# Transposes of the probabilities: four in a row, or one behind each of four score matmuls

## What was changed

The scores of a group are issued matmul by matmul. In the loop over pairs of tiles, one 128x128 transpose is issued behind each of the first four of a group's six score matmuls, with the same operands and into the same bank as before. The wait for `pT_split`, and in the third group of a tile the one for `probs_ready`, moves with the first transpose from behind the sixth score matmul to behind the first. The score matmuls keep their order among themselves. The scores and transposes ahead of the loop, and the last two tiles of a head behind it, are issued as before.

```diff
--- before.py
+++ after.py
@@ -499,17 +499,30 @@
                                    wo_hi[:, wr, :], wo_lo[:, wr, :], d == 0, d == DC - 1)
                 mm.then_inc(proj_ready, 1)
 
-            def scores(g, unit2, s):
+            def scores(g, unit2, s, between=None):
 
                 if g % 2 == 0:
                     pe.wait_ge(logits_ready, unit2 + g // 2 + 1)
                 q = bass.ds(s * P, P) if not isinstance(s, int) else slice(s * P, (s + 1) * P)
+                ms = slice(g * BANK, (g + 1) * BANK)
+                n = 0
                 for k in range(DC):
-                    mm = three(bank(g), qT_hi[:, k, q], qT_lo[:, k, q],
-                               kT_hi[:, k, g * BANK:(g + 1) * BANK], kT_lo[:, k, g * BANK:(g + 1) * BANK],
-                               k == 0, k == DC - 1)
+                    for a, b in ((qT_hi, kT_hi), (qT_hi, kT_lo), (qT_lo, kT_hi)):
+                        mm = nc.tensor.matmul(bank(g), a[:, k, q], b[:, k, ms], start=(n == 0), stop=(n == 5))
+                        if between is not None:
+                            between(n)
+                        n += 1
                 if g % 2 == 1:
                     mm.then_inc(scores_ready, 1)
+
+            def probs_block(g, par, group, b):
+
+                if b == 0:
+                    pe.wait_ge(pT_split, group + 1)
+                mm = nc.tensor.transpose(pT_bank(g, False)[:, b * P:(b + 1) * P],
+                                         logits[:, par, g * BANK + b * P:g * BANK + (b + 1) * P], ident[:])
+                if b == 3:
+                    mm.then_inc(pT_ready, 1)
 
             def transpose_probs(g, par, group, last_tile=False):
 
@@ -560,14 +573,17 @@
                     i = 2 * pair
                     for k2 in range(2):
                         for g in range(GROUPS):
-                            scores(g, u2 + 2 * i + 2 * k2, i + k2)
                             group = g4 + 4 * i + (4 * k2 + g - 8)
-                            if g < 2:
-                                transpose_probs(g + 2, k2, group + 2)
-                            else:
-                                if g == 2:
+                            to, par = (g + 2, k2) if g < 2 else (g - 2, 1 - k2)
+
+                            def block(n):
+                                if n > 3:
+                                    return
+                                if g == 2 and n == 0:
                                     pe.wait_ge(probs_ready, ub + i + k2)
-                                transpose_probs(g - 2, 1 - k2, group + 2)
+                                probs_block(to, par, group + 2, n)
+
+                            scores(g, u2 + 2 * i + 2 * k2, i + k2, block)
                             if g == 0:
                                 pe.wait_ge(rows_added, ub + i + (k2 - 1))
                             weigh(g, k2, group)
```

## The program it belongs to

```python
q = (x @ Wq).reshape(h, n, d)
k = (x @ Wk).reshape(h, n, d)
v = (x @ Wv).reshape(h, n, d)
a = jnp.einsum('hnd,hmd->hnm', q, k) * scale
a = a + spatial_encoding + edge_encoding        # both are adj
mask = spatial_encoding == 0.0
a = jnp.where(mask, -1000000.0, a)
a = jax.nn.softmax(a, axis=-1)
a = jnp.where(mask, 0.0, a)
out = jnp.einsum('hnm,hmd->hnd', a, v)
out = out.transpose(1, 0, 2).reshape(n, h * d)
return out @ Wout
```

## The kernel as it stood

| what | value |
|---|---|
| median of 3 runs (lowest, highest) | 2109.63 us (2107.92, 2109.93) |
| span of the profiled execution | 2107.3 us |
| TensorE matmul busy | 2077.0 us, 99% |
| TensorE weight load busy | 1363.9 us, 65% |
| VectorE busy | 1195.5 us, 57% |
| ScalarE busy | 828.0 us, 39% |
| mean granted TensorE clock | 0.995 |
| chain that ended last | TensorE 97%, VectorE 2%, issue 1% |

### Profiler output for the unedited kernel

How to read it: one execution, slowest core, us unless ns; L and a number is a source line. 1 busy time by engine, 2 the same in 40 slices (tenths; PEclk the granted TensorE clock), 3 DMA queues, 4 the chain that set the end, 5 groups by cost and what they waited for, 6 DMA issues and landing times.

```text
span 2107.3 us, 40612 instructions
## 1 busy us (share of the span) xinstructions
PE 2077.0 (99%) x13521; PEld 1363.9 (65%) x13521; DVE 1195.5 (57%) x2358; ACT 828.0 (39%) x1270; POOL 131.6 (6%) x80
## 2 busy tenths in 40 slices
PE   7999999999999999999999999999999999998999
PEld 6566676667666676667666676667666676665666
DVE  7766655555555555555555555555545556666644
ACT  5433444344433444344433343344334343334322
POOL 1444200000000000000000000000000000011200
PEclk9999999999999999999999999999999999999999
DMA  6644202221222202221222202221222102222000
GB/s 209 236 163 171 108 24 100 80 80 45 80 80 80 84 21 100 80 80 45 80 80 81 83 21 98 80 80 45 80 80 89 71 26 94 80 80 81 11 10 21
DMA packets 37278, 170.21 MB, mean 81 GB/s; under 512 B 3444, under 2 KB 15750, under 8 KB 18822
## 3 DMA queue, kind: packets, MB, share of 16 engines
q1 hardware_dynamic: 37254, 169.90, 22.3%
HBM read 151.01 MB, written 18.87 MB: 81 GB/s over the span
## 4 chain that ended last, share of the span: by engine, by line
PE 97%; DVE 2%; issue 1%; ACT 0%; POOL 0%; DVEq 0%; POOLq 0%; ACTq 0%
PE psum L530 21%; PE psum L462 18%; PE psum L464 18%; PE psum L463 18%; PE psum L532 11%; PE psum L519 11%; DVE w_parts L816 0%; DVE pT_lo L1079 0%; PE psum L471 0%; DVE wo_lo L816 0%; DVE pT_hi L1077 0%; DVE w_parts L822 0%; DVE bias L923 0%; DVE vo L878 0%; DVE vT_lo L878 0%
## 5 line engine op out<-in xcount | busy, mean ns | idle before, releaser
L530 PE MATMUL psum<-vo,pT_hi 128*128 128x512 f16 x2048 | 692.9, 379 | 0.2
L703 ACT ACTIVATE pT_hi<-psum 128x512 f16<-128x512 f32 x512 | 301.7, 594 | 784.3 <-PE psum L519 783.9
L532 PE MATMUL psum<-vo,pT_lo 128*128 128x256 f16 x2048 | 558.2, 273 | 0.0
L900 DVE TENSOR_TENSOR pT_lo<-psum,pT_hi 128x512 f16<-128x512 f32 x512 | 352.6, 690 | 356.4 <-ACT pT_hi L703 356.3
L462 PE MATMUL psum<-k_mem,q_mem 128*128 128x512 f16 x1024 | 388.5, 379 | 0.0
L463 PE MATMUL psum<-k_mem,q_mem 128*128 128x512 f16 x1024 | 388.3, 379 | 0.0
L464 PE MATMUL psum<-k_mem,q_mem 128*128 128x512 f16 x1024 | 388.3, 379 | 0.0
L530 PEld LDWEIGHTS psum<-vo,pT_hi 128*128 128x128 f16 x2048 | 200.4, 98 | 183.9 <-DVE pT_lo L900 1.6
L519 PEld LDWEIGHTS psum<-ident,logits 128*128 128x128 f32 x2048 | 253.5, 141 | 93.9 <-DVE pT_lo L900 1.9
L519 PE MATMUL psum<-ident,logits 128*128 128x128 f32 x2048 | 305.9, 273 | 0.0
L697 ACT ACTIVATE logits<-logits,negmax 128x2048 f32<-128x2048 f32 x128 | 255.4, 1995 | 63.5 <-DVE negmax L895 63.5
(11 more groups left out here) (116 smaller groups left out, 1940.3 us busy)
## 6 DMA issues: line engine op xcount, KB each, us to landing
bias<-bias_tiles SPq DMA_DIRECT2D x112, 1024.0 KB, 4.8
adj_raw<-in_adj SPq DMA_DIRECT2D x16, 1024.0 KB, 6.8
bias_tiles<-bias SPq DMA_DIRECT2D x16, 1024.0 KB, 4.8
x_raw<-in_x SPq DMA_DIRECT2D x8, 256.0 KB, 2.7
rows<-in_x SPq DMA_DIRECT2D x2, 1024.0 KB, 8.6
logits<-in_L_ffn_w SPq DMA_DIRECT2D x8, 256.0 KB, 3.7
bias<-in_L_ffn_w SPq DMA_DIRECT2D x8, 256.0 KB, 6.5
logits<-in_L_gnn_Wk SPq DMA_DIRECT2D x3, 512.0 KB, 13.4
```

The lines of the kernel that those rows point to most:

```text
L530: nc.tensor.matmul(bank(OUT0 + par), pT_hi[:, g, sl], vo[:, t].rearrange("p a d -> p (a d)"), start=(t == 0), stop=False)
L532: mm = nc.tensor.matmul(bank(OUT0 + par)[:, D:2 * D], pT_lo[:, g, sl], vo[:, t, 0], start=False, stop=(t == NT - 1))
L703: nc.scalar.activation(pT_hi[:, g], pT_bank(g, last_tile), ACT.Copy).then_inc(pT_hi_ready, 1)
L900: nc.vector.tensor_tensor(pT_lo[:, g], pT_bank(g, last_tile), pT_hi[:, g], ALU.subtract).then_inc(pT_split, 1)
```

## Measured

Slower: a run takes 0.58% more time than it did.

The changed kernel took 2121.46 us (median, 2119.93 to 2122.11) against 2108.79 us for the kernel before (2107.92 to 2109.93): a ratio of 1.0058, with a 95% interval of 1.0045 to 1.0071. It is slower by 12.7 us. The profiled executions span 2119.3 and 2107.3 us, 12.0 us apart. The runs of every kernel here fall into two groups about 2 us apart (2107.9 and 2109.8 us for the kernel before), so a median of a few runs can lie in either group, and differences of that size are read from the traces.

The account below looks back on a forecast made before the run. The prediction took TensorE to bound the loop, with no change in steady state and a 1.08 us stop at the start of each of eight heads, 8.6 us in all: 2118 us, between 2112 and 2123.

Parts of the forecast that it names:

- Steady state costs nothing: Mid-loop, a transpose takes 0.11 us behind a transpose and ahead of a float16 matmul alike, so nothing changes.
- the margin of the moved wait: In mid-loop, waiting earlier is free: the split ending at 605.72 serves transposes of the group beginning at 608.14.
- A stop of 1.08 us at the start of each head's loop: Behind each head's first score matmul, TensorE waits for the split from 550.75 to 551.83; 8 x 1.08 = 8.6 us.
- Nothing later gives the time back: After the stop at each head's start, TensorE stays the bound, so the whole 8.6 us, 0.4%, is lost.
- The way to no loss that was named: In the loops, 1,792 transposes between score matmuls take 98 ns, not 108, saving 18 us: 2100 us; faster given 0.12.

## Afterwards

### Why the prediction was right on the direction and short on the size

The forecast was 2118 us, 8.6 us more than before, within 2112 to 2123; the kernel took 2121.46 us, 12.7 us more. The main cause of the 12.7 us is the place of a wait. Issuing the first transpose behind the first score matmul takes its wait, for VectorE to have split the group that held its PSUM bank, ahead of five score matmuls that do not need it. At the start of each head's loop that split is not done yet, and TensorE, which bounds the kernel, stops for 1.05 us (first to second score matmul 1.37 us, against 0.325 elsewhere). Moving only the waits, with the transposes left in a row, made the kernel 2116.06 us and each head 0.99 us longer, beside 2109.50 us for the kernel before. Putting the old order back in the one group that begins the loop brought the changed kernel to 2112.82 us and took 1.00 us off each head.

- **Steady state costs nothing: right.** The prediction read from the trace before that a transpose takes 0.11 us behind another transpose and ahead of a float16 matmul alike, so that the order cannot matter. It read the margin of the moved wait in one group only; after the change no other group of the loop shows a wait of the transposes for the split. A group takes 3.03 us as before, and with the old order put back in the two groups of every eight that stand at the ends of each head's loop, and three quarters of the transposes still interleaved, the kernel took 2109.74 us, a ratio of 1.0003 (0.9993 to 1.0012). On the spacing of score matmuls, the Trainium skill, "TensorE: Matmul & The Clock Gate", section "Back-to-back issue gap", gives about 216 ns for an isolated matmul of 512 columns at the full clock, and 131 ns as a sustained figure; the trace, with a granted clock of 1.00 in these stretches (the higher level, 2.4 GHz), has 0.215 to 0.217 us in a row of six, so the first agrees and the second does not hold here.
- **A stop of 1.08 us at the start of each head's loop, 8.6 us in all: right.** It measured 1.05 us (first to second score matmul 1.36 or 1.37 us in each of the eight heads), and 8 x 1.05 = 8.4 us. It could be read from the trace before, because the split's end, the moment at which TensorE would newly ask for it, and the matmuls that had hidden the wait all stood there.
- **"Nothing later gives the time back" was right, but something later adds to it: this term was missing.** The prediction checked what the transposes wait for, and not who waits for the score matmuls. Four transposes of 0.108 us now stand ahead of the last score matmul of each group, so it ends 0.43 us later, and VectorE's row maximum with it. In the middle of the loop no wait came of it. At the end of a head's loop no scores are left to hide it: VectorE works for 4.65 us, with no gap over 0.15 us, from the row maximum to a split, with a row addition and the next head's row statistics between them, and TensorE's value matmuls wait for that split. They start 1.07 us behind the start of the transposes issued just ahead of them, where it was 0.63. With the old order put back in the group that ends the loop alone (one group of every eight), that wait fell from 3.0 us in the whole span back to none in the list, and each head took 0.43 us less.
- **The sum.** 8 x 1.05 = 8.4 us for the starts, 7 x 0.44 = 3.1 us for the ends of the first seven heads, and 0.3 us for the last, whose group at that place takes 2.04 us (1918.36 to 1920.40) instead of 1.75 (1906.73 to 1908.48): 11.8 us. The two profiled spans lie 12.0 us apart, and the interval of the timed ratio is 9.5 to 15.0 us. The prediction's 8.6 us was the first term alone, and lies below that interval. The measured time fell into the stated range by the width of the range, which had no term for the ends of the heads.
- **The way to no loss that was named, a transpose that takes 98 ns instead of 108 between score matmuls, did not occur:** 0.11 us in both orders. (Its 2100 us kept the stop of 8.6 us: 2109.6 + 8.6 - 18.) With the old order back at both ends of the loop, the 168 transposes of a head that remained interleaved saved nothing (236.62 us a head, 236.59 before).

What holds the split at the end of a head was first put down by the author, ahead of the run with the old order in the group that ends the loop, to the exponential and the copy of ScalarE as well. The trace of the changed kernel says otherwise, though no run moved VectorE's work away to show it. ScalarE copies two groups in one record that starts at 727.21 and lasts 1.06 us, so the first copy is done near 727.8 (an estimate, by the 0.58 to 0.60 us of single copies). The split starts at 728.35, straight behind VectorE's own row statistics (728.24). So VectorE's queue holds it for the last half microsecond. The copy comes later too, since the exponential ahead of it also waits for the row maximum.

The Trainium skill, "TensorE: Matmul & The Clock Gate", section "Architectural detail: the array is 16× 32×32, not 1× 128×128", says that VectorE is strictly first in, first out, and that TensorE's queue can pull weight loads ahead of matmuls in flight. The trace agrees with the first, in that the split, with its input there near 727.8, stayed behind the last two of five small statistics operations (727.91 and 728.24). Of the second this stop shows nothing: no matmul and no weight load of TensorE started between 553.74 and 554.94, though the next score matmul needed nothing of the split.

### What to carry to other kernels

When work moves forward in the queue of the engine that bounds a kernel, its waits move with it, and everything that stood behind it moves back: price both, who is asked earlier and who is released later. Steady state may hide both completely; look at the first and the last turn of each loop, where the pipeline's slack is not there, and multiply by how often the loop is entered. Interleaving to hide weight loads can pay only where the trace shows that the spacing of the instructions in a row is more than they take alone: here it was 0.11 us in both.

### What the runs showed of the hardware beyond that

- A float32 weight load is recorded at 141 ns, longer than the 0.108 us spacing of transposes in a row, and still it does not set that spacing: behind a score matmul, with 0.217 us to hide in, the transpose takes the same 0.11 us. Where a wait kept the load from starting early, it did show: the stopped transpose took 0.17 us to the next matmul.
- TensorE's busy time for weight loads rose from 1363.9 to 1405.8 us with the same 13,521 loads, because the records of transposes' loads in a row overlap and those of interleaved ones do not: at 141 ns each on record, 2,048 loads in rows covered 253.5 us before, and 1,792 interleaved ones cover 252.7 us after. It is no sign of more work.
